# A graph layer on one core: 28 extra transfers on GpSimd in the head

### What does this kernel compute?

```python
h = relu(layernorm(x))                       # 12500 x 128
xe = concatenate([h[src], efeats], axis=1)   # 400000 edges, 128 + 64
x_proj = (xe @ W_proj_w.T + W_proj_b).reshape(-1, 4, 32)
e = sum(x_proj * attn_vec, axis=-1)
ex = exp(e - segment_max(e, dst)[dst])
alpha = ex / segment_sum(ex, dst)[dst]
h_neigh = segment_sum(x_proj * alpha[:, :, None], dst)
y = relu((h_neigh + h) @ W_out_w.T + W_out_b)
out = x + layernorm(y) * ln_gamma + ln_beta
```

### What was edited?

After its constants GpSimd fills selmem with zeros, waits until VectorE has cleared rowi (the row numbers, so every indirect transfer reads row 0), and makes 28 transfers of x rows into eight places of selmem, at most eight under way: 24 indirect ones (20 plain, of 128 to 16 rows, two of them with 32 columns; two with a bound; two that add to what is there) and four direct ones. Then it waits for all of them, and goes on with its wait for s_seg. The loop of the attention overwrites selmem later.

```diff
--- before.py
+++ after.py
@@ -35,6 +35,13 @@
 LAG = 6
 BIG = 1.0e30
 EPS = 1e-5
+WARM = [(128, 128, "plain"), (128, 128, "plain"), (127, 128, "plain"), (127, 128, "plain"),
+        (126, 128, "plain"), (126, 128, "plain"), (125, 128, "plain"), (125, 128, "plain"),
+        (124, 128, "plain"), (124, 128, "plain"), (120, 128, "plain"), (120, 128, "plain"),
+        (112, 128, "plain"), (112, 128, "plain"), (64, 128, "plain"), (64, 128, "plain"),
+        (16, 128, "plain"), (16, 128, "plain"), (128, 32, "plain"), (128, 32, "plain"),
+        (128, 128, "bounded"), (128, 128, "bounded"), (128, 128, "add"), (128, 128, "add"),
+        (128, 128, "direct"), (128, 128, "direct"), (16, 128, "direct"), (16, 128, "direct")]
 UNROLL = 4
 GRP = 4
 
@@ -159,6 +166,7 @@
         rowf = ids_flat[:, 2 * LB + BLK:2 * LB + 2 * BLK] if TILES * NS >= 10 * BLK else sb("rowf", [P, BLK])
         rowi = sb("rowi", [P, BLK], I32)
 
+        s_warm = [sem(f"s_warm{i}") for i in range(8)]
         s_w = sem("s_w")
         s_wd = sem("s_wd")
         s_blk = sem("s_blk")
@@ -278,6 +286,9 @@
 
             return sum(max(0, min(GRP, BLK - GRP * i)) for i in range(g % 4, g + 1, 4))
 
+        def x_rows(width):
+            return x if width == D else x.rearrange("n (k w) -> (n k) w", w=width)
+
         def settle(eng):
 
 
@@ -383,6 +394,28 @@
                                pattern=[[1, P]], channel_multiplier=-1).then_inc(s_const, 1)
             pool.iota(iota[:], pattern=[[1, 2 * P]], base=0, channel_multiplier=0,
                       allow_small_or_imprecise_dtypes=True).then_inc(s_const, 1)
+
+            pool.memset(selmem[:], 0.0).then_inc(s_const, 1)
+            pool.wait_ge(s_const, 5)
+            pool.wait_ge(s_wc, 1)
+            for n, shape in enumerate(WARM):
+                rows, width, mode = shape
+                into = selmem[0:rows, (n % 8) * 512:(n % 8) * 512 + width]
+                if n >= 8:
+                    pool.wait_ge(s_warm[n % 8], 16 * (n // 8))
+                if mode == "plain":
+                    pool.indirect_dma_start(into, None, x_rows(width), bass.IndirectOffsetOnAxis(
+                        ap=rowi[0:rows, 0:1], axis=0)).then_inc(s_warm[n % 8], 16)
+                if mode == "bounded":
+                    pool.indirect_dma_start(into, None, x_rows(width), bass.IndirectOffsetOnAxis(
+                        ap=rowi[0:rows, 0:1], axis=0), bounds_check=N - 1, oob_is_err=False).then_inc(s_warm[n % 8], 16)
+                if mode == "direct":
+                    pool.dma_start(into, x[0:rows, :]).then_inc(s_warm[n % 8], 16)
+                if mode == "add":
+                    pool.indirect_dma_start(into, None, x_rows(width), bass.IndirectOffsetOnAxis(
+                        ap=rowi[0:rows, 0:1], axis=0), compute_op=ALU.add).then_inc(s_warm[n % 8], 16)
+            for n in range(8):
+                pool.wait_ge(s_warm[n], 16 * len(range(n, len(WARM), 8)))
 
             pool.wait_ge(s_seg, 7)
             pool.tensor_tensor(nc_v[0:NS, :].rearrange("p (t e) -> p t e", e=P),
```

### What does the profiler show before the change?

One profiled execution on the slowest core, in us unless ns is written; L12 is line 12 of the kernel. 1 busy time (PEld: TensorE's weight loads), 2 busy tenths in 40 slices (PEclk: granted clock), 3 DMA queues, 4 the chain that ended last, 5 costly groups with the idle time before them and its releaser, 6 DMA issues.

```text
span 4329.8 us, 90216 instructions
## 1 busy us (share of the span) xinstructions
PE 3628.9 (84%) x21236; PEld 3160.5 (73%) x21236; DVE 3110.1 (72%) x9489; ACT 2395.0 (55%) x5081; POOL 3084.7 (71%) x3232
## 2 busy tenths in 40 slices
PE   4688888888888888888888888888888888888868
PEld 3577777777777777777777777777777777777757
DVE  6577777777777777777777777777777777777755
ACT  5355555555555555555555556555555555555534
POOL 0777777777777777777777777777777777777655
PEclk9678878877888888878887888888878788788878
DMA  5533333333333333333333333333333333333244
GB/s 134 150 80 88 77 78 86 78 78 86 77 80 85 79 87 81 83 83 78 88 79 80 87 79 87 79 88 79 82 84 79 85 79 78 87 79 85 68 117 122
DMA packets 204876, 374.56 MB, mean 87 GB/s; under 512 B 74705, under 2 KB 138850, under 8 KB 196495
## 3 DMA queue, kind: packets, MB, share of 16 engines
q0 software_dynamic: 103136, 217.81, 20.9%
q1 hardware_dynamic: 100202, 154.02, 14.9%
q10 hardware_dynamic: 1282, 0.46, 0.1%
HBM read 346.20 MB, written 25.88 MB: 86 GB/s over the span
## 4 chain that ended last, share of the span: by engine, by line
PE 46%; issue 15%; DVE 13%; DMA 10%; POOL 10%; DVEq 3%; ACT 1%; POOLq 0%; SPq 0%; ACTq 0%
PE ps L539 29%; PE ps L491 12%; POOL work L403 9%; DMA work<-table_dram,meta 9%; DVE U L861 5%; DVE ext L764 1%; DVE work L841 1%; DVEq L848 1%; DVE work L711 1%; DVEq L861 1%; DVE suf L750 1%; DVE ccomp L777 1%; DVE carry L773 1%; PE ps L525 1%; POOL neigh_dram L420 1%
## 5 line engine op out<-in xcount | busy, mean ns | idle before, releaser
L403 POOL DMA_INDIRECT work<-table_dram,meta x3125 | 2955.9, 946 | 1088.5 <-issue 917.9
L539 PE MATMUL ps<-work,selmem 128*128 128x133 f32 x12500 | 2188.3, 334 | 197.9 <-DVE U L861 98.4
L539 PEld LDWEIGHTS ps<-work,selmem 128*128 128x128 f32 x12500 | 1930.2, 233 | 337.9 <-DVE U L861 252.6
L861 DVE TENSOR_TENSOR U<-U,ps 128x266 f32 x3125 | 1327.4, 425 | 628.2 <-PE ps L539 536.5
L1045 ACT ACTIVATE selmem<-selmem 128x768 f32<-128x768 f32 x1125 | 895.3, 796 | 1302.0 <-PE ps L539 1275.8
L1039 ACT ACTIVATE selmem<-iota,ncrel 128x256 f32<-128x256 f32 x3125 | 1354.6, 493 | 1.3 <-issue 1.3
L491 PE MATMUL ps<-we,work 64*128 64x132 f32 x6250 | 1197.3, 332 | 38.0 <-DVE work L711 26.5
L491 PEld LDWEIGHTS ps<-we,work 64*128 64x128 f32 x6250 | 952.3, 222 | 224.6 <-issue 103.7
L711 DVE TENSOR_TENSOR work<-work,ps 128x396 f32<-128x396 f32 x1125 | 590.3, 525 | 190.4 <-DMA work<-table_dram,meta 186.1
L841 DVE TENSOR_TENSOR work<-work,ps 128x384 f32<-128x384 f32 x1125 | 576.3, 512 | 0.0
L525 PE MATMUL ps<-r,hot 1*128 1x4 f32 x250 | 60.9, 312 | 165.9 <-DVE r L817 163.1
(11 more groups left out here) (110 smaller groups left out, 1945.6 us busy)
## 6 DMA issues: line engine op xcount, KB each, us to landing
work<-in_ef SPq DMA_DIRECT2D x125, 800.0 KB
work<-table_dram,meta POOLq DMA_INDIRECT x3125
seg<-in_seg SPq DMA_DIRECT2D x125, 50.8 KB
neigh_dram<-U SPq DMA_DIRECT2D x1, 6272.0 KB, 25.4
U<-neigh_dram SPq DMA_DIRECT2D x24, 256.0 KB, 2.9
out_h<-selmem SPq DMA_DIRECT2D x24, 256.0 KB, 2.3
table_dram<-U SPq DMA_DIRECT2D x4, 1320.0 KB, 6.7
meta<-in_meta SPq DMA_DIRECT2D x125, 37.5 KB
```

The source lines that it names most:

```text
L403: pool.indirect_dma_start(G[q][:, t, 0:TW], None, table, bass.IndirectOffsetOnAxis(ap=meta_sb[q][:, t:t + 1], axis=0)).then_inc(s_gat[q][c ...
L539: mm = pe.matmul(agg_ps[t % 3][:, b * UW:(b + 1) * UW], sel[cc % 3][:, t - cc * CT, b * P:(b + 1) * P], G[pe_slot[0]][:, t, :], start=True ...
L861: dve.tensor_tensor(two, two, agg_ps[t % 3][:, 0:2 * UW], ALU.add).then_inc(s_acc, 1)
```

### How long did it take before?

| what | value |
|---|---|
| time, median of 3 runs | 4326.48 us (4324.19 to 4335.1) |
| span of the profiled execution | 4329.8 us |
| GpSimd (POOL) busy | 3084.7 us, 71% |
| TensorE (PE) busy | 3628.9 us, 84% |
| VectorE (DVE) busy | 3110.1 us, 72% |
| gathers (L403), 3125 of them | 2955.9 us busy, 917.9 us idle before them put down to issue |
| scatters (L420), 98 of them | 122.0 us busy |
| chain that ended last | PE 46%, issue 15%, DVE 13%, DMA 10%, POOL 10% |

### What did the forecast say?

The prediction took the kernel to be bounded by GpSimd's gathers, 3125 at 1.25 us, about 3900 of 4326 us. It added 3 us of head delay and nothing on the loop to 4326.5 us: 4329 us, between 4317 and 4342 us.

### What happened to the run time?

The edit hardly moved the run time (+0.37%).

| | before | after |
|---|---|---|
| time, median of 18 runs each | 4315.16 us (4298.79 to 4335.1) | 4329.74 us (4320.52 to 4347.66) |
| ratio | | 1.0037, 95% interval 1.0021 to 1.0053 |
| profiled execution: its time | not listed | 4326.14 us |
| span of the profiled execution | 4329.8 us | 4324.1 us |
| GpSimd (POOL) busy | 3084.7 us | 3126.4 us |

The kernel became slower by 14.6 us (4329.74 minus 4315.16). The two spans say the opposite, since each is one execution out of a spread of 27 to 36 us; what they show reliably is the head, row by row. The next fence is the timeline of the kernel after; its rows answer to the earlier trace rows in their order.

A forecast was written before the change was run, and what follows sets the result against it.

The forecast's parts named there:

- the loop itself would keep its pace: Gather loop on GpSimd: 3125 gathers at 1.25 us, about 3900 of 4326 us, unchanged by the transfers if started on time.
- the transfers could be priced like gathers: Head, GpSimd: 28 transfers at 1.25 us each are 35 us, from about 11 us to a last issue at about 46 us.
- the head had some 12 us to spare: Head: from last issue (46 us) to subtraction (50.72 us), plus about 7 us until TensorE uses it at 63.2 us.
- VectorE could hold a transfer up: Head: VectorE's long operations on the ids (3.50 us, and the scan after it) may delay a transfer and use up slack.
- the packets would compete with the ids: Head: extra packets compete with the load of the ids, whose arrival at 29.83 us leads the chain of waits.
- 1 to 5 us on the head: Head: total predicted delay from VectorE's holds and the competing packets, most likely 3 us; nothing on the loop.
- a first-use cost of the second scatter: Tail: 18.26 instead of 0.98 us; if paid in the head, about 4311 us; faster by over 0.3% had chance 0.10.
- The predicted 4329 us: Whole kernel: 4326.5 us plus 3 us of head delay, between 4317 and 4342 us.
- 3 us were added: Head: the most likely delay, added to the base of 4326.5 us.
- The most likely call: Whole kernel: time within 0.3% of before, chance 0.75; slower by over 0.3% had 0.15, faster 0.10.

### Why was the prediction right about the time and wrong about the head?

The main cause of the measured 14.6 us is that GpSimd got to its subtraction 21.4 us late (72.12 instead of 50.72 us), so TensorE stood 13.3 us at its first transpose of the ids and the first gather came 14.9 us late (128.51 instead of 113.59 us). The loop, a chain of gathers and sums that takes some 4000 us whenever it starts, carried that to the end. This is shown without the change's transfers: with fills in place of them, holding the subtraction back to 72.73 us, the first gather came at 128.89 us and the kernel took 4336.07 us against 4315.07 us (ratio 1.0046, interval 1.0022 to 1.0070).

- That the loop itself would keep its pace held as far as the profiles can show: the gathers took 2955.0 us busy against 2955.9 us, and from the first gather to the first scatter it took 4012 us against 4033 us, in profiles that vary by some 37 us. The suspicion that the transfers left the gathers' queue slower fell, because in the run with fills, which transferred nothing, the queue's packets took a larger share (25.1% of the DMA engines) than with the change (24.5%; 22.5% before), and the loss was there all the same.
- That the transfers could be priced like gathers, 28 times 1.25 us, was the step that failed. They took 59.4 us from the first issue to the subtraction, not 35 us: 9.5 us more because VectorE's comparison and scan of the ids held two issues (3.87 and 7.60 us, where their like take 0.97 us), 11.7 us in two waits for landings, and 3.2 us in uneven issues. The transfers go round eight places, so a place is waited for as soon as its landing takes longer than eight issues (10 us); here landings took up to 20.0 us, and the price had none of it.
- That the head had some 12 us to spare (5 us from the last issue to the subtraction, 7 us from the subtraction's end to TensorE's use of it) followed in its first part from that wrong end. The slack of 7.0 us at TensorE was real and was used up: 21.4 us in, 14.4 us out.
- That VectorE could hold a transfer up, and that the packets would compete with the ids, was right in kind and too small in size: together I put 1 to 5 us on the head. With the first ten transfers alone, which leave GpSimd idle well before its subtraction, the competition by itself made the first gather 4.4 us late (118.03 us). With all 28 the late ids (by 5.4 us) were hidden: TensorE was ready 1.1 us later, and then waited for the subtraction.
- That a first-use cost of the second scatter might be paid in the head, the way to a faster kernel, was rightly given little: that scatter took 18.25 us after the change, against 18.26 us before, and ended 0.88 us behind VectorE's multiplications in both.
- The predicted 4329 us agrees with the measured 4329.74 us by an offset of two errors. It was built on 4326.48 us, the median of three runs, which over 18 runs is 4315.16 us; and 3 us were added where 14.6 us were due. The most likely call, a change within 0.3%, just missed by the measured ratio, 0.37%; its interval, 0.21% to 0.53%, leaves open on which side of 0.3% the change lies.

Why the landings were so long stays open. Moving all transfers behind the subtraction made the stores of the table slow instead (18.2 us to land, from 6.6 us) and left the first gather 10.9 us late; 28 equal transfers made it worse (20.2 us late); different rows of x, with the row counts of the change, helped by 2.7 us. That the transfers share the DMA engines with the other loads and stores would fit, but wasn't isolated, and it may not be all: with 28 equal transfers, each reading one row of x over and over, a packet of theirs took 0.59 us of an engine, against 0.14 us for a packet in the loop of the kernel before.

### What carries over to other kernels?

A wait in the head is free time only up to what waits behind it: look for the last moment at which the waiting engine's next result is used, and price what is put there by issue, by landing when places are reused, and by the other engine's long operations that can hold an issue. Where the loop behind the head keeps its pace, read the effect of a change at the start of the loop, in one profile, rather than from spans that vary by 30 us. And take the base of a forecast from enough runs: three runs stood 11 us above eighteen.

### What did the runs show of the hardware that I had not expected?

VectorE and GpSimd hold each other up for whole operations. An issue that fell into VectorE's scan of the ids lasted 7.60 us instead of 0.97 us, and one in its comparison of them 3.87 us; away from them the same two issues took 0.99 and 0.98 us. The other way round, GpSimd's subtraction held a VectorE operation of 0.13 us for 4.52 us in the kernel before. In the tail the held scatter is the second, or in some runs the first or the third, though VectorE's multiplications run beside the earlier ones too; where it is the second its end lies 0.88 us behind the last multiplication. The Trainium skill, in SBUF — State Buffer, section "SBUF: two separate sides", says that a VectorE operation with two inputs in SBUF and a GpSimd operation that reads SBUF exclude each other: whichever starts first has the shared ports for the whole instruction, and the other blocks. The trace agrees in the head (7.60 and 4.52 us), if the issue of an indirect transfer, which reads its row numbers from SBUF, counts as such an operation; in the tail the hold (18.25 us) lasted through a whole run of multiplications and not one. For a transfer held by VectorE, the same section of the Trainium skill puts the release about 0.115 us behind VectorE's end; here the issue ends 0.79 to 0.88 us behind it.

The issue time of an indirect transfer depends on its number of rows, and not by size: 2.56 us for 127 rows, against 0.96 us for 128; in the same profile 0.97 us for 126, 1.18 us for 125 and 1.30 us for 124. The Trainium skill, in DMA: Bandwidth & Descriptors, section "Why a DMA increments its semaphore by 16 and not by 1", says that a transfer of 127 partitions can run on one engine alone, while 128 spread over 16. The trace shows the longer issue; on how many engines it ran, no view here shows.
